# A graph network's second neighbour sum in three parts, summed while the next part is scattered, with filler products in two stages

## The edit

The tiles are sorted by source in three parts of 768, 512 and 384 tiles, each with its own region of DRAM, its own block starts (the counts by block are made per part, from the tiles in destination order, three turns later in the first stage) and its own padding tiles, so that 294 pairs of padding tiles are written in the message stage instead of 98. The second sum has 125 chunks instead of 110. The 94 of the first two parts are summed inside the pick loop, four chunks to each pair of pick chunks, in pairs 28 to 41 and 44 to 53 of 55; the last 31 are summed after the last scatter as before. A pair is 32 steps. TensorE gets 8 products of 512 columns with zero operands in each group of the message stage, and 10 in each group of the pick stage in the pairs before the first sum; they add zero. SyncE loads the rows of the overlapped chunks into two buffers, and VectorE makes their one-hot keys and adds their results into Y.

```diff
+FILL_0, FILL_1 = 8, 10
...
+PASSES = (768, 512, 384)
+NPASS = len(PASSES)
+PADS = EPAD - E
+USED = [n + BLOCKS for n in PASSES[:-1]] + [(PASSES[-1] * P - PADS) // P + BLOCKS]
+SCHUNKS = [-(-(n + BLOCKS) // CH) for n in PASSES]
+FIRST_C = [sum(SCHUNKS[:z]) for z in range(NPASS)]
+TILES_BY = [sum(PASSES[:z + 1]) for z in range(NPASS)]
+OV = FIRST_C[-1]
+FCH = SCHUNKS[-1]
+FBODIES = FCH // RSLOTS
+ALLC = OV + FCH
...
+def pick_phases():
+
+    plan, at = [(0, 1, None, 0)], 1
+    for z in range(NPASS - 1):
+        a = -(-(-(-(TILES_BY[z] + BLOCKS) // CH)) // 2)
+        plan.append((at, a, None, 0))
+        s, n = FIRST_C[z], SCHUNKS[z]
+        plan.append((a, a + 1, s, 4))
+        full = n // 4
+        plan.append((a + 1, a + full, s + 4, 4))
+        at = a + full
+        if n % 4:
+            plan.append((at, at + 1, s + full * 4, n % 4))
+            at += 1
+    plan.append((at, PAIRS, None, 0))
+    return [p for p in plan if p[1] > p[0]]
+
+
+PICK_PHASES = pick_phases()
...
+            def pad_tile(a, b):
+
+                t = sp.value_load(lastrow[:, a, ds(b, 1)], min_val=0, max_val=ROWS_D - CH * P + CH - 1)
+                sp.dma_start(rows_d[ds(t, P, CH), :], const("pad")).then_inc(S("pads_out"), 16)
+
+            def pad_tiles(b):
+
+                sp.wait_ge(S("pads_out"), b * 32 + fixed)
                 plain(sp)
-                for a in range(two):
-                    c = sp.value_load(lastrow[0:1, a, 0, ds(b, 1)], min_val=0, max_val=CHUNKS - 1)
-                    q = sp.value_load(lastrow[0:1, a, 1, ds(b, 1)], min_val=0, max_val=CH - 1)
-                    sp.dma_start(flat_v[ds(c, 1), :, ds(q * RW, RW)].rearrange("a p w -> (a p) w"), const("pad")) \
-                        .then_inc(S("pads_out"), 16)
+                for a in range(2):
+                    pad_tile(a, b)
...
+            padded = NPASS * BLOCKS
...
+            def feed(j, k, sums, first):
+                c = j * 2 + k
+                if first in FIRST_C:
+                    z = FIRST_C.index(first)
+                    landed(z)
+                    for s, h in ((first, first % 2), (first + 1, 1 - first % 2)):
+                        wait(sp, "sum_done", (s - 1) * GPC)
+                        srows_in(s, h)
+                if not (isinstance(c, int) and c + 2 >= CHUNKS):
+                    sp.wait_ge(S("pick_oh"), (c + 1) * GPC)
+                    loc_in(c + 2, k)
+                for s, h in sums:
+                    after = [FIRST_C[z + 1] for z in range(NPASS - 1) if isinstance(s, int) and s < FIRST_C[z + 1]]
+                    if not (isinstance(s, int) and s + 2 >= after[0]):
+                        sp.wait_ge(S("sum_done"), (s + 1) * GPC)
+                        srows_in(s + 2, h)
+
+            pick_loop(sp, feed)
...
             for r in range(RSLOTS):
                 rows_in(r, r)
-            with sp.Fori(1, BODIES) as j:
+            with sp.Fori(1, FBODIES) as j:
                 for r in range(RSLOTS):
-                    sp.wait_ge(S("sum_done"), ((j - 1) * RSLOTS + r + 3) * GPC)
+                    sp.wait_ge(S("sum_done"), ((j - 1) * RSLOTS + r + 3) * GPC + OV * GPC)
...
+            def digit_fields():
+
+                dve.wait_ge(S("packed_in"), 16)
+                link(vs.tensor_scalar(packed, fldi[1][:, 0:TILES], 28, None, ALU.logical_shift_right))
+                link(vs.tensor_copy(hi_b, packed))
+                link(vs.tensor_scalar(packed, fldi[1][:, 0:TILES], 25, NLO - 1, ALU.logical_shift_right, ALU.bitwise_and))
+                link(vs.tensor_copy(lo_b, packed))
+
             for i in range(1, LN_TURNS):
                 norm_scale(i)
                 if i + 1 < LN_TURNS:
                     norm_stats(i + 1)
-                digit_onehots(i - 1)
+                if i == DIG_AT:
+                    digit_fields()
+                if i >= DIG_AT:
+                    digit_onehots(i - DIG_AT)
+            for i in range(LN_TURNS - DIG_AT, DPIECES):
+                digit_onehots(i)
...
+            def sum_blocks():
+
+                tmp = digits.bitcast(bf16)[:, 0:SS * (BLOCKS - 1)].rearrange("p (s b) -> p s b", s=SS)
+                vs.tensor_scalar(step_at, const("step"), float(P), None, ALU.mult)
+                link(vs.tensor_copy(bstep_s, const("done")))
+                for z in range(NPASS):
+                    link(vs.tensor_tensor(tmp, step_at.unsqueeze(2).to_broadcast([P, SS, BLOCKS - 1]),
+                                          base_s[:, z, 1:BLOCKS].unsqueeze(1).to_broadcast([P, SS, BLOCKS - 1]), ALU.is_ge))
+                    link(vs.tensor_reduce(part_s, tmp, axis=AX.X, op=ALU.add))
+                    link(vs.tensor_tensor(bstep_s, bstep_s, part_s, ALU.add))
+                vs.tensor_scalar(boff_s, bstep_s, float(P), None, ALU.mult).then_inc(S("src_tables"), 1)
...
+            def sum_keys(s, k, g):
+
+                if g == 0:
+                    dve.wait_ge(S(f"rows_in{k}"), rows_turn(s, k))
+                wait(dve, "sum_done", (s - 1) * GPC + g + 1)
+                vs.tensor_tensor(skeys[g].rearrange("p (q e) -> p q e", e=P),
+                                 srows[k][:, g * G:(g + 1) * G, KEY:KEY + 1].to_broadcast([P, G, P]),
+                                 iota_f.unsqueeze(1).to_broadcast([P, G, P]), ALU.is_equal).then_inc(S("key_oh_v"), 1)
+
+            def sum_add(s, g, offs):
+
+                n = s * GPC + g
+                dve.wait_ge(S("sum_done"), n + 1)
+                wait(dve, "bank_free", n)
+                yb = Y[:, ds(offs[g], 512)]
+                vs.tensor_tensor(yb, yb, bank(GPC + g), ALU.add).then_inc(S("bank_free"), 1)
+
+            def picks_and_sums(j, k, sums, first):
+                offs = [group_offsets(s, sumrow, (regs, regs_o)[i]) for i, (s, h) in enumerate(sums)]
+                layer1_pick(j, k)
+                for i, (s, h) in enumerate(sums):
+                    for g in range(GPC):
+                        sum_keys(s, h, g)
+                        if i:
+                            sum_add(sums[0][0], g, offs[0])
+                for g in range(GPC if sums else 0):
+                    sum_add(sums[-1][0], g, offs[-1])
+
+            dve.wait_ge(S("steprow_in"), 96)
+            pick_loop(dve, picks_and_sums)
...
+            def keep_warm(o, count):
+
+                for _ in range(count):
+                    mm(o, zeros_b[:, 0:P], zeros_b[:, :], start=False, stop=True, skip_group_check=True)
...
+                    pe.wait_ge(S("agg_zero"), n + 1)
+                    keep_warm(bank(1 + g), FILL_0)
                     wait_tiles("tiles_in", n)
                     sum_rows(g, k, n)
...
-            mm(rank_ps, ident, base_s, start=True, stop=True)
-            for k in range(2):
-                layer0(0, k)
-            with pe.Fori(1, TCHUNKS // 2) as j:
-                for k in range(2):
-                    layer0(j, k)
+            for z in range(NPASS):
+                a, b = (TILES_BY[z] - PASSES[z]) // (2 * CH), TILES_BY[z] // (2 * CH)
+                layer0(a, 0, fresh=z)
+                layer0(a, 1)
+                with pe.Fori(a + 1, b) as j:
+                    for k in range(2):
+                        layer0(j, k)
...
+            def picks(j, k, alone=True):
                 c = j * 2 + k
                 step_offsets(c)
                 step_slots(c)
                 for g in range(GPC):
                     n = c * GPC + g
+                    if alone:
+                        keep_warm(bank(7), FILL_1)
                     wait_tiles("bank_clear", n)
                     pe.wait_ge(S("pick_oh"), n + 1)
                     for q in range(G):
@@ -1535,22 +1704,36 @@
                                start=False, stop=True, skip_group_check=True)
                     m.then_inc(S("picked"), 1)
 
-            pe.wait_ge(S("steprow_in"), 80)
+            def overlapped_sum(s, h):
+
+                step_offsets(s, sumrow)
+                for g in range(GPC):
+                    pe.wait_ge(S("key_oh_v"), s * GPC + g + 1)
+                    wait(pe, "bank_free", (s - 1) * GPC + g + 1)
+                    mm(bank(GPC + g)[:, P:], zeros_b[:, 0:P], zeros_b[:, P:], start=True, stop=True)
+                    for q in range(G):
+                        o = bank(GPC + g)[:, 0:P] if q == 0 else ps[:, GPC + g, ds(rel(g, q), P)]
+                        m = mm(o, srows[h][:, g * G + q, 0:F], skeys[g][:, q * P:(q + 1) * P],
+                               start=q == 0, stop=True, skip_group_check=True)
+                    m.then_inc(S("sum_done"), 1)
+
+            def picks_and_sums(j, k, sums, first):
+                picks(j, k, alone=first == "alone")
+                for s, h in sums:
+                    overlapped_sum(s, h)
+
+            pe.wait_ge(S("steprow_in"), 96)
...
+            pick_loop(pe, picks_and_sums)
```

More of the change, by code:

```diff
@@ L63 @@
 DROWS, DW = DCOLS * NHI, DCOLS * NLO
+DIG_AT = 3
 NG = 2
@@ L71 @@
 FINW = NPAD // FIN
-ROWS_D = (CHUNKS + 1) * CH * P
```

(99 more changed lines are left out.)

176 lines of the change are left out of this document (84 added, 92 removed).

## The program it belongs to

```python
N, F, E = 12500, 128, 212500                     # nodes, features, edges; edges sorted by dst
h = maximum(layernorm(x), 0)
msg = (h[src] @ W_msg.T + b_msg) + edge_embed[edge_type]
messages = segment_sum(msg, dst, N)              # first neighbour sum, by dst
x = x + gru_cell(messages, h)
h = maximum(layernorm(x), 0)
agg = segment_sum(h[dst], src, N)                # second neighbour sum, by src
h = (1 + eps) * h + agg
h = relu(batchnorm(h @ W1.T + b1))
x = x + h @ W2.T + b2
```

## The kernel as it stood

| | |
|---|---|
| time, median of 3 | 6111.86 us (6107.59 to 6122.0) |
| time of the profiled execution | 6102.28 us, its span 6100.0 us |
| busy, share of span | PE 51%, PEld 41%, DVE 41%, ACT 33%, POOL 59% |
| DMA, mean over the span | 76 GB/s |
| gathers (line 565) | 1,664, 1581.0 us busy, 950 ns each |
| scatters (line 595) | 1,664, 1617.2 us busy, 972 ns each |

### Its profile

One profiled execution on the slowest core, in us unless ns is written; L12 is line 12 of the kernel. 1 busy time (PEld: TensorE's weight loads), 2 busy tenths in 40 slices (PEclk: granted clock), 3 DMA queues, 4 the chain that ended last, 5 costly groups with the idle time before them and its releaser, 6 DMA issues.

```text
span 6100.0 us, 80977 instructions
## 1 busy us (share of the span) xinstructions
PE 3133.1 (51%) x16643; PEld 2511.8 (41%) x16644; DVE 2478.8 (41%) x4557; ACT 2001.8 (33%) x4208; POOL 3595.5 (59%) x3971
## 2 busy tenths in 40 slices
PE   4555555565565555558733333333333333337776
PEld 4333444444444444446533223222323232337775
DVE  8555555656666565656600000000000000027774
ACT  5222222222222232224522222222222222238786
POOL 2555566666665666662266666666666666666561
PEclk8555555555555555668755555555555555569999
DMA  4222211111111111112222222222222222236664
GB/s 143 57 57 60 56 53 43 42 43 43 41 44 41 43 42 43 42 44 57 64 73 72 71 69 76 71 69 71 73 73 71 69 75 68 76 117 223 222 220 142
DMA packets 251755, 466.48 MB, mean 76 GB/s; under 512 B 66550, under 2 KB 169129, under 8 KB 237581
## 3 DMA queue, kind: packets, MB, share of 16 engines
q0 software_dynamic: 106944, 226.05, 12.7%
q1 hardware_dynamic: 144717, 239.48, 12.0%
HBM read 315.00 MB, written 150.28 MB: 76 GB/s over the span
## 4 chain that ended last, share of the span: by engine, by line
another core or an unknown queue 31%; issue 25%; PE 22%; SPq 6%; DVE 6%; ACT 5%; ACTq 2%; DMA 1%; DVEq 1%; POOL 1%; POOLq 0%
PE ps L1562 7%; PE ps L1534 6%; PE ps L1409 4%; SPq L397 2%; SPq L398 2%; PE ps L1423 2%; PE ps L1431 2%; SPq L399 1%; ACT sb_ring L780 1%; ACTq L776 1%; ACT sb_counts L694 1%; DVE sb_blks L1090 1%; SPq L408 1%; DMA rows_by_src<-sb_cf 1%
## 5 line engine op out<-in xcount | busy, mean ns | idle before, releaser
L565 POOL DMA_INDIRECT sb_ring<-msg_table,sb_idxslot x1664 | 1581.0, 950 | 1057.7 <-SPq L410 542.4
L595 POOL DMA_INDIRECT rows_by_src<-sb_ring,sb_idxslot x1664 | 1617.2, 972 | 858.5 <-issue 510.6
L1534 PE MATMUL ps<-sb_H,sb_oh 128*128 x3520 | 863.0, 413 | 1537.5 <-issue 1010.4
L1534 PEld LDWEIGHTS ps<-sb_H,sb_oh 128*128 128x128 f32 x3520 | 723.2, 298 | 1677.6 <-issue 1674.3
L1409 PE MATMUL ps<-sb_ring,sb_oh 128*128 x3520 | 880.2, 424 | 424.4 <-issue 183.1
L1236 DVE TENSOR_SCALAR sb_oh<-sb_oh,sb_cf 128x512 f32<-128x512 bf16 x440 | 208.1, 494 | 2181.4 <-remote 1407.5
L1409 PEld LDWEIGHTS ps<-sb_ring,sb_oh 128*128 128x128 f32 x3520 | 755.0, 312 | 500.8 <-issue 492.4
L694 ACT CAST sb_counts<-ps 54x512 bf16<-54x512 f32 x440 | 254.4, 578 | 1878.1 <-remote 963.0
L780 ACT COPY sb_ring<-ps 128x512 f32<-128x512 f32 x416 | 242.2, 582 | 1785.5 <-remote 1358.6
L1121 DVE TENSOR_TENSOR sb_Y<-sb_Y,ps 128x512 f32 x440 | 300.9, 684 | 618.1 <-remote 356.2
L1562 PE MATMUL ps<-sb_oh,sb_H 128*128 128x128 f32 x3520 | 432.9, 281 | 163.9 <-issue 118.6
(11 more groups left out here) (216 smaller groups left out, 3403.0 us busy)
## 6 DMA issues: line engine op xcount, KB each, us to landing
sb_H<-rows_by_src SPq DMA_DIRECT2D x110, 1088.0 KB, 5.0
sb_oh<-step_targets SPq DMA_DIRECT2D x110, 512.0 KB
sb_ring<-msg_table,sb_idxslot POOLq DMA_INDIRECT x1664
rows_by_src<-sb_ring,sb_idxslot POOLq DMA_INDIRECT x1664
rows_by_src<-sb_cf SPq DMA_DIRECT2D x198, 68.0 KB
msg_table<-sb_oh SPq DMA_DIRECT2D x14, 448.0 KB, 3.2
sb_oh<-in_x SPq DMA_DIRECT2D x49, 128.0 KB, 2.2
x_after_layer<-sb_H SPq DMA_DIRECT2D x49, 128.0 KB, 1.9
```

The costliest lines, as they stand in the source:

```text
L565: pool.indirect_dma_start(out=ring[:, r * G + q, 0:F], out_offset=None, in_=table_d[:, :], in_offset=bass.IndirectOffsetOnAxis(ap=idxslot[ ...
L595: pool.indirect_dma_start(out=rows_d[:, :], out_offset=bass.IndirectOffsetOnAxis(ap=idxslot[:, h, g * G + q:g * G + q + 1], axis=0), in_=r ...
L1534: m = mm(picked_ps[:, ds(slot, P)], pick[g][:, q * P:(q + 1) * P], H[:, ds(off, P)], start=False, stop=True, skip_group_check=True)
```

## A guess before measuring

GpSimd's gathers were taken to pace the message stage, waiting on slots that follow TensorE's sums, and its scatters the pick stage. 6112 - 395 (tail) - 330 (messages) - 60 (picks) + 70 (added) = 5397 us, range 5200 to 5620.

## Measured

The kernel now needs 4.6% more time.

The changed kernel takes 6397.06 us, median of 8 runs, against 6112.72 us before: ratio 1.046, with a 95% interval from 1.0443 to 1.0477. It is slower by about 284 us. The profiled execution spans 6402.9 us against 6100.0 us.

The account below looks back on a forecast made before the run.

Parts of the forecast that it names:

- The tail: Sums after the last scatter: 110 chunks become 31, at 5.0 us a chunk, 395 us saved.
- The overlapped pairs: Pick stage's overlapped half: four chunks of sums (16 x 0.98 us) and more DMA per 44 us pair cost 20 us.
- The message stage: Fillers bring the full clock for most of a group; the pace per gather goes from 1.54 to 1.34 us, 330 us saved.
- The picks before the first sum: First half of the pick stage: fillers speed it a little, worth about 80 us.
- What was added: 196 more pairs of padding tiles, later counting by source, more tables and waits where overlapped parts begin: about 70 us more.
- The way to slower: Message stage's clock stays low, fillers cost 660 us more, total about 6390 us; slower by over 0.2% given 0.07.

## Review

### Why the prediction was wrong

The forecast was 5397 us, 5200 to 5620; the kernel takes 6397 us.

**The main cause.** The 24 pairs of pick chunks that carry sums take 68.0 us instead of 44.2 us, 571 us in all, and that is more than the 396 us by which the tail gets shorter. GpSimd's indirect scatters and the sums do not run beside each other: while a burst of scatters runs, VectorE learns of TensorE's finished groups late (in one half pair it went on at 4822.76 us, just after the burst, though the group it needed is recorded as done by 4812.6), and TensorE waits for VectorE in turn; after the burst the rest of the sums runs at 2 us a group, and GpSimd has nothing to scatter until the next picks, since those stand behind the sums in TensorE's queue. Over pairs 28 to 41 the semaphore increment of a group of sums is recorded a median of 2.2 us after its last product, 17.9 us at most; in the tail of the same kernel, where no indirect DMA runs, 0.015 us at most. After its wait in that half pair TensorE also has the lower clock, 0.59 from 4824 to 4831 us where it had 1.00 from 4810 to 4819, and a group there takes 2 us instead of 1. With the 1,664 indirect scatters replaced by plain stores from ScalarE's queue, and the same products, additions and loads, a pair took 41.1 us and the increments came 0.015 us after the products at the latest. What in a scatter holds them up stays open, and the profile can't tell whether TensorE finishes late or only its increments arrive late. The Trainium skill (Perfetto Trace Analysis, "Tensor Engine Instruction (MATMUL, LD_WEIGHTS)") says why: the end shown for a matmul is estimated from its size, and the semaphore update is pushed only once PSUM has acknowledged the writes. The late starts of VectorE and ScalarE are measured; no run here separates the two causes.

**The tail.** It was to save 79 chunks of 5.0 us, 395 us. Right: 551 us became 154.

**The overlapped pairs.** This is the step that failed worst. The prediction added up the products of the sums (16 groups of 0.98 us) and found room for them in 44 us, at a price of 20 us in all; the price was 571 us. The work does fit: without indirect scatters the same pair takes 41 us. It doesn't fit beside them. With VectorE's comparisons left out and its waits for the sums of the chunk before gone, a pair still took 67.7 us, so it is not the amount of VectorE's work either.

**The message stage.** Fillers were to lift the clock and save 330 us, on the ground that GpSimd's slots come back after TensorE's sums. The clock did rise, from 0.56 to 0.82 of 2.4 GHz. The stage got longer, from 2619 to 2705 us between the first products of its first and its last group. With the fillers taken out and the clock back at 0.55, it took 2654 us. So the products' speed did not set the pace, and the step that failed is that a slot's return, which follows TensorE's sums, would come sooner with faster sums. With plain loads instead of the indirect gathers it took 2079 us: the gathers, and the hand-overs that come late beside them, set it, in shares that no run separates. A wait that follows TensorE's work was read as a wait for TensorE's work; the idle time that the profile lays to "remote" (a releaser that it could not name), 392.6 us of ScalarE's in the 853 us from 806 to 1659 us before the change, was passed over:

```profile
ACT sb_counts L694 <- remote: 392.6, 59, 12.6
```

The increments of a group's last products came late there too: a median of 1.7 us after them from 806 to 2664 us of the kernel before (275 of 317 increments are recorded), against 0.014 us at the latest with the plain loads.

**The picks before the first sum.** Fillers were to save 80 us; they cost 48 (1261 us with them, 1213 without, 1216 before the change).

**What was added.** 70 us were put down for padding tiles, counting and tables. About 75 came: 24 ahead of the message stage, some 47 for the padding tiles (in the run without fillers a group takes 6.17 us while they are written and 5.93 afterwards, over 196 groups) and up to 4 between the stages. The size was about right.

**The way to slower.** It was named as a clock that stays low, for 6390 us. The time is close to that by chance; the clock was high where it was said to be low.

**The sum of what was measured.** By medians the fillers cost 77 us and the overlap 75 us (against the same kernel with all sums in the tail); 15 more chunks of 5.0 us are 75 us, and padding, counting and tables some 75. Together that is about 302 us, where the medians differ by 284 us and the two profiled spans by 303. The two medians compared with come from runs beside which the kernel before took 12 us longer, so the sum holds to some 20 us and no better.

### What to carry to other kernels

Work that fits into the idle time of the engines by its busy time is hidden only if the hand-overs keep up. Before overlapping a chain of TensorE and VectorE with a stream of GpSimd's indirect DMAs, look in the trace for how long after a product the engine that waits for it starts, with and without the stream. Fillers pay only where a product's own duration ends the wait that sets the pace: a higher granted clock alone is no gain (0.82 against 0.55 here, and 77 us lost). And when the overlapped work stands in the same in-order queue as what feeds the bounding engine, everything that delays it starves that engine.

### What the runs showed of the hardware

- While GpSimd's indirect scatters run back to back (0.97 us each and 0.30 us between), TensorE's semaphore increments are recorded late: in pairs 28 to 41 a median of 2.2 us and at most 17.9 us after the product's recorded end, and in the half pair shown VectorE went on 10 us after it. With plain stores from another queue, at 180 GB/s instead of 109, the increments come 0.015 us after the product at the latest, as they do in the tail.
- The same holds beside indirect gathers. In the changed kernel the increments of each group's last products (806 to 2000 us) are recorded a median of 0.7 us and at most 9.6 us after the product, beside plain loads of the same size 0.014 us at the latest. A group of the message stage takes 6.27 and 5.98 us beside them, 4.95 and 4.31 us beside the plain loads.
- Plain stores from ScalarE's queue let the first 28 pairs of picks run in 765 us instead of 1261, with ScalarE issuing four stores in about 2 us.
- Replacing VectorE's comparisons with two SBUF inputs by memsets left a pair of pick chunks with sums at 68.3 us instead of 68.0.
- The fillers raised the granted clock from 0.55 to 0.82 in the message stage and from 0.56 to 0.79 in the lone picks.
